# Relative-position embedding normalised one tile later, key-position products placed inside value products, output weights loaded later

### Which function is being tuned?

```python
q = shape_heads(hidden_states @ Wq + bq)      # 16 heads of 32
k = shape_heads(hidden_states @ Wk + bk)
v = shape_heads(hidden_states @ Wv + bv)
scores = jnp.einsum('bhsd,bhkd->bhsk', q, k) / jnp.sqrt(jnp.float32(hd * scale_factor))
mu = rel_emb.mean(-1, keepdims=True)
var = rel_emb.var(-1, keepdims=True)
re = (rel_emb - mu) / jnp.sqrt(var + 1e-05) * ln_g + ln_b
pos_k = shape_heads(re @ Wpk + bpk)
pos_q = shape_heads(re @ Wpq + bpq)
c2p = jnp.einsum('bhsd,hkd->bhsk', q, pos_k)  # then taken along rel + span
p2c = jnp.einsum('bhsd,hkd->bhsk', k, pos_q)  # then taken along -rel + span
scores = scores + c2p / bias_scale + p2c.swapaxes(-1, -2) / bias_scale
probs = jax.nn.softmax(scores, axis=-1)
ctx = jnp.einsum('bhsk,bhkd->bhsd', probs, v)
return ctx @ Wo + bo
```

### What does the change do?

Three things move. VectorE takes the first tile straight away and does the statistics and the first step of the embedding's layer norm behind tile 1; the last two steps (times `ln_g`, plus `ln_b`) go to GpSimd, and TensorE turns the result at tile 5. The wait of ScalarE for all four weight matrices becomes one for two of them, at tile 1. In the value stage the first key-position product of a tile goes between the first part and the other two parts of that tile's values, and VectorE copies it ahead of the value additions. In the attention phase the load of `Wo` is issued behind the loads of `c2p` and `p2c`.

```diff
--- before.py
+++ after.py
@@ -124,7 +124,7 @@
             AT = sb("AT", [P, NC, TOK])
 
             WR = sb("WR", [P, 4, NC, D])
-            proj_loaded = sem("proj_loaded")
+            proj_loaded = [sem("pos_weights_loaded"), sem("head_weights_loaded")]
             wo_loaded = sem("wo_loaded")
             w1_loaded = sem("w1_loaded")
 
@@ -132,7 +132,7 @@
                 for k in ks:
                     name = ("Wpk", "Wpq", "hWq", "hWk")[k]
                     sp.dma_start(WR[:, k, :, :], a[name].rearrange("(c p) n -> p c n", p=P)
-                                 ).then_inc(proj_loaded, 16)
+                                 ).then_inc(proj_loaded[k // 2], 16)
 
 
 
@@ -824,6 +824,12 @@
     x_biased = sem("hx_biased")
     NQ = 2 * NI
 
+    REL, REL_TURN = 2, 5
+
+    def nth(t):
+
+        return t + 1 if t < REL else t + 2
+
     def heads_read(m):
 
         r = m // 2 + 1
@@ -870,6 +876,11 @@
                 here = slice(t * P, (t + 1) * P)
                 pool.wait_ge(a_hi_ready, t + 1)
                 low_part(A_lo[:, :, here], AT[:, :, here], A_hi[t % 2][:, :, :], a_lo_ready)
+                if t == REL + 1:
+                    pool.wait_ge(rel_step, 1)
+                    pool.tensor_tensor(reln[:, :], rel[:, :], ln_g[:, :], ALU.mult).then_inc(rel_step, 1)
+                    pool.wait_ge(rel_step, 2)
+                    pool.tensor_tensor(reln[:, :], reln[:, :], ln_b[:, :], ALU.add).then_inc(rel_step, 2)
             pool.wait_ge(wqk_hi_ready, NC)
             for c in range(NC):
                 low_part(Wq_lo[:, c, :], Wq[:, c, :], Wq_hi[:, c, :], wqk_lo_ready)
@@ -913,7 +924,7 @@
             def turn_positions():
 
                 pe.wait_ge(relT_ready, 1)
-                pe.wait_ge(proj_loaded, 64)
+                pe.wait_ge(proj_loaded[0], 32)
                 for k, Wp in enumerate((Wpk, Wpq)):
                     for g in range(G):
                         for c in range(NC):
@@ -926,7 +937,7 @@
                     project(t)
                 if t == T - 1:
                     turn_positions()
-                if t == 1:
+                if t == REL_TURN:
                     pe.wait_ge(rel_step, 4)
                     transposes(pe, bank[7], reln, NC).then_inc(rel_turned, 1)
                 if t:
@@ -970,7 +981,7 @@
                                          pos[k][rows, g, lo:lo + W], start=True, stop=True)
                 last.then_inc(qp_done, 1)
 
-            def values(t):
+            def values_begin(t):
                 if t == 0:
                     pe.wait_ge(wv_hi_ready, NC)
                     pe.wait_ge(wv_lo_ready, NC)
@@ -979,8 +990,10 @@
                 else:
                     pe.wait_ge(v_ready, 4 * (t - 3))
                 here = slice(t * P, (t + 1) * P)
-                dst = bank[4 + t % 4][:, :]
-                products(pe, dst, lambda c: XT_hi[:, c, here], lambda c: Wv_hi[:, c, :], first=True)
+                products(pe, bank[4 + t % 4][:, :], lambda c: XT_hi[:, c, here], lambda c: Wv_hi[:, c, :], first=True)
+
+            def values_end(t):
+                here, dst = slice(t * P, (t + 1) * P), bank[4 + t % 4][:, :]
                 products(pe, dst, lambda c: XT_hi[:, c, here], lambda c: Wv_lo[:, c, :])
                 products(pe, dst, lambda c: XT_lo[:, c, here], lambda c: Wv_hi[:, c, :], last=True
                          ).then_inc(v_done, 1)
@@ -992,9 +1005,11 @@
                 heads(1, m)
                 positions(0, m)
             for t in range(T):
-                values(t)
+                values_begin(t)
                 if t < 4:
                     positions(1, 2 * t)
+                values_end(t)
+                if t < 4:
                     positions(1, 2 * t + 1)
 
         def read_heads(eng, k, m, write):
@@ -1024,19 +1039,17 @@
 
         @block.vector
         def _(dve):
-            dve.wait_ge(pos_loaded, 64)
-            dve.bn_stats(stats[:, T, :], rel[:, :]).then_inc(stats_ready, 1)
-            dve.wait_ge(stats_ready, 1)
-            dve.bn_aggr(mv[:, T, :], stats[:, T, :]).then_inc(mv_ready, 1)
-            dve.wait_ge(std_ready, 1)
-            dve.reciprocal(rstd[:, T:T + 1], std[:, T:T + 1]).then_inc(rstd_ready, 1)
-            dve.wait_ge(rstd_ready, 1)
-            dve.tensor_scalar(rel[:, :], rel[:, :], mv[:, T, 0:1], rstd[:, T:T + 1], ALU.subtract, ALU.mult
-                              ).then_inc(rel_step, 1)
-            dve.wait_ge(rel_step, 1)
-            dve.tensor_tensor(reln[:, :], rel[:, :], ln_g[:, :], ALU.mult).then_inc(rel_step, 1)
-            dve.wait_ge(rel_step, 2)
-            dve.tensor_tensor(reln[:, :], reln[:, :], ln_b[:, :], ALU.add).then_inc(rel_step, 2)
+            def normalize_positions():
+                dve.wait_ge(pos_loaded, 64)
+                dve.bn_stats(stats[:, T, :], rel[:, :]).then_inc(stats_ready, 1)
+                dve.wait_ge(stats_ready, REL + 1)
+                dve.bn_aggr(mv[:, T, :], stats[:, T, :]).then_inc(mv_ready, 1)
+                dve.wait_ge(std_ready, REL + 1)
+                dve.reciprocal(rstd[:, T:T + 1], std[:, T:T + 1]).then_inc(rstd_ready, 1)
+                dve.wait_ge(rstd_ready, REL + 1)
+                dve.tensor_scalar(rel[:, :], rel[:, :], mv[:, T, 0:1], rstd[:, T:T + 1], ALU.subtract, ALU.mult
+                                  ).then_inc(rel_step, 1)
+
             def low_tokens(t):
                 dve.wait_ge(XT_ready, t + 1)
                 dve.tensor_tensor(XT_lo[:, :, t * P:(t + 1) * P],
@@ -1048,17 +1061,19 @@
                 dve.tensor_tensor(X[:, t, :], bank[t % 2][:, :], X[:, t, :], ALU.add).then_inc(x1_ready, 1)
                 dve.wait_ge(x1_ready, t + 1)
                 dve.bn_stats(stats[:, t, :], X[:, t, :]).then_inc(stats_ready, 1)
-                dve.wait_ge(stats_ready, t + 2)
+                dve.wait_ge(stats_ready, nth(t))
                 dve.bn_aggr(mv[:, t, :], stats[:, t, :]).then_inc(mv_ready, 1)
-                dve.wait_ge(std_ready, t + 2)
+                dve.wait_ge(std_ready, nth(t))
                 dve.reciprocal(rstd[:, t:t + 1], std[:, t:t + 1]).then_inc(rstd_ready, 1)
-                dve.wait_ge(rstd_ready, t + 2)
+                dve.wait_ge(rstd_ready, nth(t))
                 if t >= 2:
                     dve.wait_ge(xn_turned, t - 1)
                 dve.tensor_scalar(xn[t % 2][:, :], X[:, t, :], mv[:, t, 0:1], rstd[:, t:t + 1],
                                   ALU.subtract, ALU.mult).then_inc(xn_ready, 1)
                 if t:
                     low_tokens(t - 1)
+                if t == REL - 1:
+                    normalize_positions()
             low_tokens(T - 1)
             for k in range(2):
                 dve.wait_ge(pos_done, k + 1)
@@ -1081,6 +1096,8 @@
                 positions(0, m)
             dve.wait_ge(hv_loaded, 32)
             for t in range(T):
+                if t < 4:
+                    positions(1, 2 * t)
                 dve.wait_ge(v_done, t + 1)
 
                 for b in range(2):
@@ -1090,7 +1107,6 @@
                                           bank[4 + t % 4][q, there].rearrange("p (s d) -> p s d", s=8),
                                           bv[q, there].rearrange("p (s d) -> p s d", s=8), ALU.add).then_inc(v_ready, 1)
                 if t < 4:
-                    positions(1, 2 * t)
                     positions(1, 2 * t + 1)
 
         @block.scalar
@@ -1102,19 +1118,18 @@
                 act.wait_ge(x1_done, t - 1)
                 high_part(A_hi[t % 2][:, :, :], AT[:, :, t * P:(t + 1) * P], a_hi_ready)
 
-            act.wait_ge(mv_ready, 1)
-            act.activation(std[:, T:T + 1], mv[:, T, 1:2], ACT.Sqrt, bias=eps[:, :]).then_inc(std_ready, 1)
-            act.wait_ge(proj_loaded, 64)
             for t in range(T + 1):
+                if t == 1:
+                    act.wait_ge(proj_loaded[1], 32)
                 if t + 2 < T:
                     high_attended(t + 2)
                 if t:
                     Wh, W_hi = (Wq, Wq_hi) if t <= NC else (Wk, Wk_hi)
                     high_part(W_hi[:, (t - 1) % NC, :], Wh[:, (t - 1) % NC, :], wqk_hi_ready)
                 if t < T:
-                    act.wait_ge(mv_ready, t + 2)
+                    act.wait_ge(mv_ready, nth(t))
                     act.activation(std[:, t:t + 1], mv[:, t, 1:2], ACT.Sqrt, bias=eps[:, :]).then_inc(std_ready, 1)
-                if t == 1:
+                if t == REL_TURN:
                     act.wait_ge(rel_turned, 1)
                     act.activation(relT[:, :, :], bank[7][:, :].rearrange("p (c n) -> p c n", c=NC), ACT.Copy
                                    ).then_inc(relT_ready, 1)
@@ -1123,6 +1138,9 @@
                     act.activation(XT_hi[:, :, (t - 1) * P:t * P],
                                    bank[2 + (t - 1) % 2][:, :].rearrange("p (c n) -> p c n", c=NC),
                                    ACT.Copy).then_inc(XT_ready, 1)
+                if t == REL - 1:
+                    act.wait_ge(mv_ready, REL + 1)
```

(4 more changed lines are left out.)

### Where does the old version spend its time?

The page is one execution under the profiler, slowest core; times in us unless marked ns, Lnnn a source line. Parts: engine busy times, 40 slices in busy tenths (PEclk is TensorE's granted clock), DMA queues, the critical chain, the costliest instruction groups (busy, mean ns, idle before and its releaser), DMA issues. The chain is left out here.

```text
span 522.6 us, 9293 instructions
## 1 busy us (share of the span) xinstructions
PE 459.1 (88%) x3720; PEld 317.0 (61%) x3720; DVE 265.0 (51%) x560; ACT 179.9 (34%) x364; POOL 168.6 (32%) x148
## 2 busy tenths in 40 slices
PE   6999988999984999999878787869695888999997
PEld 2476854433333888877657576747574666864444
DVE  3838124323325774232454685759775783015555
ACT  0414133313241533222221143553244575234332
POOL 0005243224001247000610142346653441008773
PEclk9989999999998999999999798989899799999999
DMA  8991052889955000036486885046001303300111
GB/s 268 311 404 43 1 218 104 322 330 423 370 173 173 1 1 0 1 99 151 126 309 171 239 225 141 4 142 261 0 1 26 138 0 100 143 0 21 41 41 61
DMA packets 23227, 72.97 MB, mean 140 GB/s; under 512 B 2320, under 2 KB 3856, under 8 KB 19728
## 3 DMA queue, kind: packets, MB, share of 16 engines
q1 hardware_dynamic: 23184, 72.38, 40.6%
HBM read 60.84 MB, written 11.53 MB: 139 GB/s over the span
## 5 line engine op out<-in xcount | busy, mean ns | idle before, releaser
L1758 POOL TENSOR_TENSOR so_lo<-so,so_hi 128x512 fp32r<-128x512 f32 x28 | 35.2, 1287 | 46.1 <-ACT so_hi L1836 46.1
L1849 DVE TENSOR_TENSOR so<-bank,M 128x512 f32<-128x512 f32 x32 | 22.1, 692 | 39.0 <-PE bank L1793 35.3
L1191 POOL TENSOR_TENSOR sc<-sc,hsmax 128x512 f32<-128x512 f32 x16 | 16.7, 1042 | 57.9 <-DVE hsmax L1281 57.9
L1836 ACT ACTIVATE so_hi<-so 128x512 fp32r<-128x512 f32 x32 | 20.1, 632 | 30.2 <-DVE so L1849 22.0
L661 PE MATMUL bank<-ctx,probT 128*64 128x512 f32 x128 | 29.2, 598 | 0.0
L1781 PE MATMUL bank<-SI,WR 128*128 128x256 f32 x128 | 27.9, 380 | 1.4 <-PEq L1594 1.4
L606 POOL TENSOR_SCALAR mask_bias<-mask 128x512 f32<-128x512 uint8 x8 | 11.9, 1488 | 52.8 <-DVE sm L703 38.3
L1781 PEld LDWEIGHTS bank<-SI,WR 128*128 128x128 f32 x128 | 24.2, 190 | 5.0 <-issue 1.8
L1134 ACT ACTIVATE qp<-bank 128x288 f32<-128x288 f32 x32 | 11.8, 425 | 35.5 <-PE bank L969 35.5
L1074 DVE COPY qp<-bank 128x288 f32<-128x288 f32 x32 | 13.2, 455 | 19.6 <-PE bank L969 19.5
L1436 PE MATMUL bank<-MU,XNT 128*128 128x256 f32 x64 | 16.9, 411 | 6.4 <-ACT XNT L1487 4.0
(11 more groups left out here) (245 smaller groups left out, 1102.0 us busy)
## 6 DMA issues: line engine op xcount, KB each, us to landing
ctx<-in_ctx SPq DMA_DIRECT2D x16, 1024.0 KB, 9.7
ctxTw<-in_ctxT SPq DMA_DIRECT2D x6, 1024.0 KB, 9.9
scr_c2p<-qp SPq DMA_DIRECT2D x8, 576.0 KB, 4.0
scr_p2c<-qp SPq DMA_DIRECT2D x8, 576.0 KB, 5.5
ctxT<-in_ctxT SPq DMA_DIRECT2D x4, 1024.0 KB, 10.6
c2p<-scr_c2p SPq DMA_DIRECT2D x8, 512.0 KB, 4.4
p2c<-scr_p2c SPq DMA_DIRECT2D x16, 256.0 KB, 5.2
WR<-in_w SPq DMA_DIRECT2D x1, 4096.0 KB, 15.7
```

The lines of the kernel that those rows point to most:

```text
L1191: pool.tensor_tensor(pairs, pairs, smax[t % 2][:, 8 * k:8 * k + 8].unsqueeze(2).broadcast_to([P, 8, S]), ALU.subtract).then_inc(shifted, 1)
L1758: eng.tensor_tensor(so_lo[n % NSO][:, :], so[n % NSO][:, :], so_hi[n % NSO][:, :].bitcast(F32), ALU.subtract).then_inc(ready, 1)
L1836: act.activation(so_hi[n % NSO][:, :], so[n % NSO][:, :], ACT.Copy).then_inc(so_hi_ready, 1)
L1849: dve.tensor_tensor(so[n % NSO][:, :], bank[g][:, :], b2x[:, g, :], ALU.add).then_inc(so_ready, 1)
```

### What were the times without the change?

| | us |
|---|---|
| median of 3 runs | 526.92 (524.0 to 533.34) |
| profiled execution, own time | 524.75 |
| its span | 522.6 |

### What did the forecast say?

TensorE was taken to set the pace from 155 to 293 us, idling in two places. Gains of 6 + 4.7 + 0.5 = 11.2 us take 526.9 to 515.7 us, range 510.5 to 521.5.

### What happened to the run time?

Run time went down by 1.5%.

| | before | after |
|---|---|---|
| median of 4 runs, us | 527.05 (524.0 to 533.34) | 515.51 (514.49 to 517.44) |
| span of the profiled execution, us | 522.6 | 514.7 |

The ratio is 0.985, with a 95% interval of 0.980 to 0.990. The ratio goes by executions in the faster state alone, which leaves out the longest of the kernel before, 533.34 us. The medians stand 2.2% apart, with that execution and without it, so the ratio's 1.5% and the medians' 2.2% are two readings of four times each; the spans of the two traces, 7.9 us apart, say 1.5%. The predicted time was 515.7 us.

A forecast was written before the change was run, and what follows sets the result against it.

The forecast's parts named there:

- The larger chance, 0.54: Whole kernel: faster by over 2% was given 0.54, within 2% 0.44, slower 0.02.
- VectorE's first work: Start of the projections: tile 0 waits only for its product, not the embedding's layer norm; gain put at 6 us.
- The price: Projections: TensorE waits about 2 us once behind tile 1; GpSimd's two steps slow VectorE by perhaps 0.5 us.
- the clock: Start of the projections: the slow clock behind TensorE's idle time should go too, another 0.8 us.
- The value stage: Values, four tiles: first position product copied during the rest of the values; 5.2 us gained, less 0.5 us for a late store.
- the tile: Value stage: a tile reckoned at 5.7 us instead of 6.84, and the first without its wait.
- The late store: Value stage: stores come closer together while DMA is 0.67 busy; 0.5 us lost should one be late.
- The output weights: Start of the attention: their load, needed after 344 us, leaves the crowded start; gain 0 to 1 us.
- The feared stalls: Attention: TensorE's unexplained 2.82 us stall appears in six more tiles, 17 us, ending near 533 us; slower given 0.02.

### Why was the prediction right?

The main cause of the measured outcome is that TensorE no longer waits in two stages: in the traces the projections take 35.94 us instead of 43.02, and the stage of values 0 to 3 takes 23.75 us instead of 27.41. That is 10.7 us, of which 2.3 us are given back in two later stages whose code is unchanged. The medians fell from 527.05 to 515.51 us, and 515.7 us was predicted. The time was right; every term of the sum was off by 0.5 to 1.1 us, the later stages had no term at all, and one mechanism was missing. The larger chance, 0.54, went to a gain of over 2%; by the ratio the gain is 1.5%, by the medians 2.2%.

**VectorE's first work, predicted 6 us, measured 7.1.** The prediction said that tile 0 need not wait for the embedding's layer norm. VectorE reaches it at 158.77 instead of 165.99 us, TensorE turns it at 161.85 instead of 168.78, 7.4 us earlier relative to the start of the phase. The price was a little smaller than told: TensorE waits 1.60 us at tile 2, where about 2 had been put down and 0.5 more for GpSimd slowing VectorE. That slowing is one VectorE step of 0.96 us instead of 0.55, and it lies within the wait. The term that was too small is the clock. Before, TensorE idled 5.1 us and soon after took 2.06 us for four matmuls; from turning tile 0 to turning tile 1 it took 4.8 us at a granted clock of 0.66, and 3.3 us at 1.00 after. That is 1.5 us where 0.8 was estimated. With the old order kept and only the wait for unneeded loads removed, the phase took 40.0 us: 3.0 us of the gain were a wait for the last of four small loads, and 4.1 us came from the new place.

**The value stage, predicted 4.7 us, measured 3.7.** The mechanism was right: VectorE's 1.78 us of additions had stood ahead of its copy. With only the copy moved ahead and TensorE's order left alone the stage took 24.98 us, 2.4 us less; the position product inside the values brought the other 1.2 us. The term that was too small is the tile, put at 5.7 us: an undisturbed one took 5.90 us, a wait of 0.54 us and 5.36 us of TensorE's work. The same work had taken 5.16 us a tile while the products stood in their old order, and over the four tiles that is most of the miss (21.50 us busy instead of 20.65, at a clock of 1.00 in both). The late store, put at 0.5 us, was sized about right: the third tile took 6.64 us, since its copy waited 3.01 us for a store to leave the buffer. With the three loads of `c2p`, and SyncE's wait ahead of them, moved behind six stores, all later tiles took 5.90 us and the stage 23.15 us, 0.6 us less. The first of these stores had been late twice: it was issued 4.4 us later in the stage, behind that wait and the issue of the loads, and it took 8.2 us to land instead of 4.3, with 1.5 MB of loads ahead of it on the same queue. The Trainium skill, page "DMA: Bandwidth & Descriptors", section "Queues, rings and completion order", says that each DMA engine takes the descriptors of a ring in ring order. The longer landing agrees with it; the run moved the loads and the wait together, so it does not show the price of the order alone.

**The output weights, predicted 0 to 1 us: no gain shows.** With the load put back at the start of the attention the kernel took 514.28 us, and that stage 51.52 us instead of 52.79. The late load is not what made the kernel faster. The feared stalls did not come either: those without a releaser add up to 4.3 us in the attention after the change, and to 4.4 us before.

**The later stages, for which the sum had no term.** They gave back 2.3 us: the norms took 57.52 us instead of 55.63 and routing 37.12 instead of 36.70. In five traces with the layer norm in its new place the norms took 56.6 to 58.4 us, in four without it 55.4 to 55.7 us. In the pair of traces a square on VectorE takes 2.34 us instead of 1.85, and the stage has a clock of 0.91 instead of 0.94, but neither explains it: with the layer norm moved alone the square took 1.23 us and the norms still 56.59 us, and in the second trace of the kernel before the clock was 0.91 and the norms took 55.37 us. Why the new place of a layer norm should lengthen code 150 us later stays open.

**What the prediction did not have: the clock in the value stage.** The terms from the first trace add up to 7.9 us, and the medians differ by 11.5 us. The old order has a wait of 1.7 us in each tile of 6.84 us. In the first trace of the kernel before the granted clock of this stage was 1.00 all the same. In a second trace of the same kernel it was 0.84, and the stage took 32.00 us instead of 27.41; with the layer norm moved and the value stage left alone it was 0.74, the stage took 35.56 us, and the median was 524.37 us, 1.5 us under that of before; with only the embedding's wait for loads shortened it was 0.89, and 30.53 us. The waits were 6.7 to 6.8 us in these three traces, the same as in the clean one. In all four traces with the new order of both engines it was 1.00, the stage took 23.15 to 24.50 us, and with the new value stage alone the four times lay at 517.62 to 519.97 us, where 19 of the kernel before beside it spread over 519.71 to 530.80. That one part lowered the median by 7.5 us, where its stage is only 2.9 us shorter than in the clean trace of before; put on top of the layer norm's new place it lowered it by 10.1 us, from 524.37 to 514.28. So the new order of the value stage is worth 3 to 4 us by its waits, and more in those executions in which the old order also lost the clock. How often the stage lost it was not traced, but the mean clock of each whole execution was recorded: of 40 of the kernel before, taken beside the experiments, 13 had 0.958 or less, and all 13 took 526.2 us or more, while the 16 executions of the four kernels with the new order had 0.963 to 0.974. That the drop in the untraced ones was in the value stage is inferred.

The Trainium skill, page "TensorE: Matmul & The Clock Gate", section "A second HAM failure mode: psum-queue depth-cycling", describes a kernel in which the engine "micro-idles between MM groups frequently enough that HAM oscillates" (HAM is what grants the clock). The traces here agree in kind, with short waits for VectorE's copy as the idle time: the same products took 5.16 us in a tile at full clock and 8.0 us at 0.68. The predicted time fell on the median to 0.2 us partly by luck, since the terms came from a clean trace and the base from a median that includes executions with a low clock. The traces explain 7.9 us of the 11.5; the other 3.6 us, which the clock can explain, happened to be about as large as the 2.9 us by which the start, the attention and the later stages ran longer.

### What carries over to other kernels?

Put on the in-order engine first what the bottleneck waits for, and ask of each wait at a phase's start whether it is for the data used next or for a whole group of loads. When a producer and a consumer meet once per tile, a short wait in each tile can have a double price: its own length, and the chance that TensorE's clock falls in the stage. One trace at full clock does not show that price, so compare the spread of the times and the mean clock of each execution, and trace twice. Look at what stands ahead of a store, in the issuing engine's stream and on the queue, before buffers are counted on to be free.

### What did the runs show of the hardware?

- In the value stage in its old order the clock fell although no wait was longer than 1.75 us and TensorE, at full clock, was busy for 5.16 of each 6.84 us. The same kernel had this stage at 1.00 in one trace and at 0.84 in another; with the layer norm moved alone it went from 1.00 to 0.70 from one tile to the next.
- With the waits cut to 1.0 us each (6.18 us a tile, VectorE's copy first and TensorE's order as before) the four value matmuls behind the last of them took 2.08 us instead of 1.20; the stretch of values 4 to 7, at 1.00 in the other traces with the new place of the copy, had a clock of 0.90.
- The same products took 5.36 us of TensorE's time a tile instead of 5.16, at full clock, once a position product stood between the parts of the values.
- TensorE stalls of 0.2 to 2.9 us with no releaser turn up in the attention of each of the nine traces, at places that change; the stage took 51.5 to 56.7 us with no change to its code but the place of one load. A change of under 2 us in such a stage can't be read from one trace.
- These stalls go with a transfer. The profile has a queue that it calls "instruction", in the kernel before 29 packets of 16 KB:

```profile
q8 instruction: 29, 0.48, 0.4%
```

Nine of them fall into the attention of each trace. All 28 stalls of 0.49 us or more ended 1.2 to 1.8 us after such a packet had landed; the one of 2.82 us before the change lasted from 315.98 to 318.80 us, and its packet came from 315.94 to 317.26. That TensorE waited there for its own instructions is the reading that fits, and no run tested it.
